# Quantised attention: the absolute value of every fourth gap on VectorE instead of ScalarE

## The chip, the cores and the metric

One core of a Trainium2 chip runs the whole program. The metric is device time in microseconds of one execution; the median of three runs is compared. PE is TensorE's matmul queue, PEld its weight loads, DVE is VectorE, ACT is ScalarE, POOL is GpSimd, SP issues the DMAs.

## What is computed

The model has four layers; the change lies in the third, an attention with quantised operands, 16 heads of 32 dimensions, 4096 queries against 4096 keys:

```python
q = _fq_sym(q, axis=-1)
k = _fq_sym(k, axis=-1)
v = _fq_sym(v, axis=2)
attn = jnp.einsum('bhqd,bhkd->bhqk', q, k)
attn = jax.nn.softmax(attn.astype(jnp.float32), axis=-1)
attn = _fq_unsigned(attn, axis=-1)      # max over a row / 255, round, clip
out = jnp.einsum('bhqk,bhkd->bhqd', attn, v)
```

For the quantisation of the probabilities and the softmax each query needs its largest score over all keys before the exponentials are taken.

## The kernel before

`quantised_attention` (line 1675) works head by head (`each_head`, line 1732): a body ahead of the first head, a loop of 15 heads, and the last one. A head has 128 steps (`STEPS`): two passes of 2048 queries, each over 32 tiles of 128 keys in two halves of 1024 queries. Two kinds of work run side by side in a step.

The main work of step n: TensorE multiplies scores (`score`, line 1967, two matmuls of 512 columns into a bank pair `ps_s[n % 2]`), ScalarE takes the exponential (`exponential`, line 2029, 128x1024), VectorE rounds it to levels two steps behind (`round_step`, line 2102), and TensorE weighs the values and sums the exponentials for two steps at once, four steps behind (`weigh`, lines 1981 and 1985).

The side work looks for the largest scores in advance, at 80 steps' distance (`SIDE_AHEAD`): in the steps 0 to 47 for the head itself, from 48 on for the next head. One side item handles 128 queries against a pair of key chunks of 512. The keys were turned into sums and differences beforehand, so max(a, b) = 0.5 * |a - b| + 0.5 * (a + b), up to the scale. TensorE makes the difference, called the gap (`gap`, line 1936, into the one bank `ps_side[0]`), and the sum (`total_of_pair`, line 1948, into `ps_side[1]`). ScalarE takes the absolute value of the gap (`distance`, line 2041) into one of two tiles `gaps` in SBUF. VectorE joins both and takes the maximum (`largest`: a memset, line 2088, that carries a wait, and the custom reduction of line 2090, which also issues an accumulator read into `part_peak`).

What sets the order: each engine has one queue in program order, written out by hand. TensorE, for a pair of steps n and n + 1 (lines 1990 to 1999): scores n and n + 1, total n, gap n + 1, weighing, total n + 1, gap n + 2. ScalarE: `distance(n)`, then `exponential(n)`. VectorE, in iteration n: `largest(n - 1)`, then `round_step(n - 2)`. Semaphores: `gap_full` and `sum_full` are raised by TensorE; `gap_used` is raised when the absolute value is done, and both the next gap matmul (line 1935) and `largest` (line 2086) wait for it; `sum_used` is raised when `largest` is done, and the next total (line 1947) waits for it. The score of step n waits for the exponential of step n - 2 (line 1964).

All eight PSUM banks are taken: four for the scores, two for the side work, one each for the weighed values and the sums. In the body ahead of the first head there are 80 side items and no main work; there odd items use the idle score banks.

Of the kernel before, what the change touches and what calls it, by code (L numbers as in the profile page):

```python
# [8 lines left out]
ALU = mybir.AluOpType  # L9
ACT = mybir.ActivationFunctionType  # L10
AX = mybir.AxisListType
# [1450 lines left out]
def query_heads(nc, x, wq, bq, q_int, q_step, values, v_inv_row, v_int, qT, k_int, k_step, key_buffers):  # L1462
# [4 lines left out]
    with ExitStack() as ctx:  # L1467
# [55 lines left out]
        def _(pool):  # L1523
            make_permutation(pool, ident, False, consts)
            pool.memset(ones[:], 1.0).then_inc(consts, 1)
            pool.memset(key_buffers[2][:, :, PARTS:PAD_COLS], 0.0)
            for t in range(TILES):
# [142 lines left out]
SIDE_AHEAD = STEPS - PASS_PEAKS + EARLY  # L1670
SIDE_FROM = STEPS
PAD_COLS = 128


def quantised_attention(nc, q_int, q_step, k_int, k_step, v_int, qT, kT, inv_rows, key_buffers, totals, inverses, mixed_out):

    with ExitStack() as ctx:
# [7 lines left out]
        gaps = [sb(f"x_gaps{n}", [P, CHUNK]) for n in range(2)]  # L1685
# [5 lines left out]
        minus_peak = sb("x_minus_peak", [P, PASS_TILES, 1])  # L1691
        q_cols = sb("x_q_cols", [P, PASS_TILES, PAD_COLS], BF16)
        k_aug = sb("x_k_aug", [AUG, ROWS], BF16)
# [9 lines left out]
        ps_side = [ps(f"x_ps_side{n}", [P, CHUNK]) for n in range(2)]  # L1703
# [10 lines left out]
        gap_full, sum_full = sem("x_gap_full"), sem("x_sum_full")  # L1714
        gap_used, sum_used = sem("x_gap_used"), sem("x_sum_used")
# [134 lines left out]
        def _(pool):  # L1850
# [4 lines left out]
            pool.memset(v_h[:], 1.0)  # L1855
            pool.memset(q_cols[:, :, AUG:PAD_COLS], 0.0)
            pool.drain().then_inc(consts, 1)
# [150 lines left out]
        @block.scalar  # L2008
        def _(act):
            act.sem_inc(exp_ready, 2)  # L2010
            act.sem_inc(gap_used, SIDE_FROM)

            def body(h, next_head, this_head):
                before = h * (PASSES * PASS_PEAKS)

                def take_sums(s):

                    act.wait_ge(weighed, h * (STEPS // PAIRED) + ((s + 1) * STEPS_PER_PASS + RING) // PAIRED)

                    act.wait_ge(out_stored, h * (PASSES * 16) + s * 16 + 32)  # L2020
                    act.activation(weighed_sum[:], ps_o[:], ACT.Copy)
                    act.activation(exp_sum[:], ps_d[:], ACT.Copy)
                    act.drain().then_inc(sums_taken, 1)

                def exponential(n):
                    act.wait_ge(scored, h * STEPS + n + 2)
                    act.wait_ge(weighed, h * (STEPS // PAIRED) + n // PAIRED + 1)
                    kt = n % STEPS_PER_PASS // 2
                    act.activation(expd[n % RING][:], ps_s[n % 2][:], ACT.Exp, bias=LN_P_LEVELS,  # L2029
                                   scale=k_step_h[:, kt:kt + 1]).then_inc(exp_ready, 1)  # L2030

                def distance(n):
                    item = side_item(before, n, next_head, this_head)
                    if item is None:
                        return
                    g, _, count = item
                    act.wait_ge(gap_full, count + 1)
                    if not this_head:
                        act.wait_ge(sum_used, count - 1)
                    bank = ps_s[0][:, 0:CHUNK] if not this_head and g % 2 else ps_side[0][:]  # L2040
                    act.activation(gaps[g % 2][:], bank, ACT.Abs).then_inc(gap_used, 1)  # L2041

                for n in range(STEPS):
                    distance(n)
                    if this_head:
                        if n % STEPS_PER_PASS == SUM_LAG:
                            take_sums(n // STEPS_PER_PASS - 1)
                        exponential(n)
                if not next_head:
                    take_sums(PASSES - 1)  # L2050
            each_head(act, body, lambda: act.wait_ge(consts, 1))

        @block.vector
        def _(dve):
            dve.sem_inc(weighed, (RING - TAIL) // PAIRED)
            dve.sem_inc(rounded, TAIL)
            dve.sem_inc(sum_used, SIDE_FROM)
            dve.sem_inc(out_stored, 32)

            def body(h, next_head, this_head):  # L2060
                before = h * (PASSES * PASS_PEAKS)

                def take_keys(of, half):

                    if not this_head:
                        dve.wait_ge(consts, 1)
                    tiles = slice(half * (TILES // 2), (half + 1) * (TILES // 2))
                    if half:
                        dve.wait_ge(exp_ready, h * STEPS + 2)
                        dve.wait_ge(weighed, h * (STEPS // PAIRED) + RING // PAIRED)  # L2070
                    elif this_head:
                        dve.wait_ge(exp_ready, h * STEPS + STEPS * 3 // 4 + 2)
                        dve.wait_ge(weighed, h * (STEPS // PAIRED) + (STEPS * 3 // 4 + RING) // PAIRED)
                    dve.tensor_copy(v_h[:, tiles, :], v_int[:, tiles, bass.ds(of * Q_DIM, Q_DIM)])
                    dve.tensor_copy(k_step_h[:, tiles].rearrange("p (t a) -> p t a", a=1), k_step[:, tiles, bass.ds(of, 1)])
                    dve.drain().then_inc(keys_ready, 1)

                def largest(n):

                    item = side_item(before, n, next_head, this_head)  # L2080
                    if item is None:
                        return
                    g, _, count = item
                    s, at = g // PASS_PEAKS, g % PASS_PEAKS
                    tile, pair = s * PASS_TILES + at % PASS_TILES, at // PASS_TILES
                    dve.wait_ge(gap_used, count + 1)
                    dve.wait_ge(sum_full, count + 1)
                    dve.memset(waited[:, n:n + 1], 0.0)  # L2088
                    bank = ps_s[0][:, CHUNK:2 * CHUNK] if not this_head and g % 2 else ps_side[1][:]
                    dve.tensor_tensor_reduce(larger[g % 2][:], bank, gaps[g % 2][:], 0.5, LOWEST, ALU.add, ALU.max,  # L2090
                                             part_peak[:, tile, pair:pair + 1]).then_inc(sum_used, 1)
                    if at == PASS_PEAKS - 1:
                        tiles = slice(s * PASS_TILES, (s + 1) * PASS_TILES)
                        dve.drain()
                        dve.tensor_reduce(peak[s][:], part_peak[:, tiles, :], AX.X, ALU.max, negate=True)
                        dve.drain().then_inc(peak_ready, 1)  # L2096

                def round_step(n):
                    step = h * STEPS + n
                    dve.wait_ge(exp_ready, step + 3)  # L2100
                    dve.wait_ge(weighed, h * (STEPS // PAIRED) + (n + RING - LEVEL_RING) // PAIRED + 1)
                    dve.tensor_scalar(levels[n % LEVEL_RING][:], expd[n % RING][:], ROUNDER, ROUNDER, ALU.add,  # L2102
                                      ALU.subtract).then_inc(rounded, 1)

                def invert_totals(turn):

                    dve.wait_ge(total_in, turn * 16 + 32)
                    dve.reciprocal(inverse[:], total[:]).then_inc(inverse_ready, 1)

                def scale_pass(turn):  # L2110

                    dve.wait_ge(inverse_wide_in, turn * 16 + 32)
                    dve.tensor_tensor(weighed_sum[:], weighed_sum[:], exp_sum[:], ALU.mult).then_inc(out_ready, 1)

                for n in range(STEPS + ROUND_LAG):

                    largest(n - 1)
                    if this_head and n >= ROUND_LAG:
                        round_step(n - ROUND_LAG)
                    if n == STEPS // 8 and this_head:  # L2120
                        take_keys(h, 1)
                    if n == STEPS * 7 // 8 and next_head:
                        take_keys(h + 1, 0)

                    for s in range(PASSES):
                        if this_head and n == s * STEPS_PER_PASS + INVERT_AT:
                            invert_totals(h * PASSES + s - 1)
                        if this_head and n == s * STEPS_PER_PASS + SCALE_AT:
                            scale_pass(h * PASSES + s - 1)
                if not next_head:  # L2130
                    invert_totals(h * PASSES + PASSES - 1)
                    scale_pass(h * PASSES + PASSES - 1)
            each_head(dve, body)
# [412 lines left out]
```

## Time and profile before

| what | us |
|---|---|
| median of 3 runs (lowest, highest) | 6706.47 (6705.43, 6711.04) |
| the profiled execution | 6713.05 |
| its span | 6711.3 |
| attention, first to last exponential | 2152.1 to 5557.1 |
| absolute values on ScalarE in the profile | 2008 of 595 ns, and 40 from the score banks |
| mean granted TensorE clock, share of full | 0.945 |

The busy share of an engine is an average over the whole program. In the attention stage the timeline is to be read by the starts of instructions: the records of neighbours overlap, so the distance from one start to the next tells what an instruction costs its queue, and its duration tells when its result is there. A bracket behind a row tells how long the engine was idle ahead of it and which instruction ended that.

### The profile page before, as it was taken

Reading aid. Unit: us, or ns where it says so; the run is one execution under the profiler, and the core shown is the slowest. Engines: PE = TensorE matmul, PEld = TensorE weight load, DVE = VectorE, ACT = ScalarE, POOL = GpSimd, SP = SyncE. Lnnn points to the kernel's source line nnn. Section 1 sums busy time; section 2 is a strip of 40 time slices with the busy share of each in tenths; the row PEclk is TensorE's granted clock in tenths of the full one; section 3 lists DMA queues with packets and bytes.
Section 4 is the critical chain, followed back from the end, with each engine's and each line's share of the span. In section 5 each row is a group of like instructions: output and inputs, shape, how many; then the busy total and the mean of one; then the engine's idle time right before and its main releaser. Section 6 shows DMA issues by size and latency. Waiting matters only on the chain. (4 is left out here: it accounts for less than half of the span.)

```text
span 6711.3 us, 98710 instructions
## 1 busy us (share of the span) xinstructions
PE 5995.2 (89%) x27490; PEld 2194.5 (33%) x27490; DVE 4171.7 (62%) x11082; ACT 3603.8 (54%) x4948; POOL 963.5 (14%) x886
## 2 busy tenths in 40 slices
PE   8888687787867999999999999999999996999999
PEld 3444233333322222223222222222222223444444
DVE  5666533314577888888888888888888873112211
ACT  1000002201105999999998999899998992110110
POOL 3333200000171102110111111110111000000000
PEclk9999898998989999999999999999999998999999
DMA  2222210133233111101110111101110102000000
GB/s 67 67 67 66 76 65 16 39 106 101 55 87 54 22 25 27 23 20 25 26 23 20 26 25 27 22 21 25 25 23 20 24 17 99 25 19 31 25 6 13
DMA packets 327970, 260.17 MB, mean 39 GB/s; under 512 B 224502, under 2 KB 241174, under 8 KB 327336
## 3 DMA queue, kind: packets, MB, share of 16 engines
q1 hardware_dynamic: 327464, 254.19, 15.4%
q8 instruction: 223, 3.65, 0.2%
q14 instruction: 283, 2.32, 0.1%
HBM read 159.12 MB, written 52.02 MB: 31 GB/s over the span
## 5 line engine op out<-in xcount | busy, mean ns | idle before, releaser
L2029 ACT ACTIVATE x_expd<-x_ps_s,x_k_step_h 128x1024 f32<-128x1024 f32 x2048 | 2281.1, 1116 | 22.9 <-PE x_ps_s L1967 11.9
L2102 DVE TENSOR_SCALAR x_levels<-x_expd 128x1024 bf16<-128x1024 f32 x2048 | 1514.6, 741 | 40.8 <-ACT x_expd L2029 32.1
L2090 DVE CUSTOM_DVE_ANT_0 x_larger<-x_ps_side,x_gaps 128x512 bf16<-128x512 f32 x2008 | 1386.2, 690 | 35.1 <-PE x_ps_side L1948 22.5
L2041 ACT ACTIVATE x_gaps<-x_ps_side 128x512 f32<-128x512 f32 x2008 | 1194.7, 595 | 176.4 <-PE x_ps_side L1936 158.8
L1967 PE MATMUL x_ps_s<-x_q_aug,x_k_aug 102*128 102x512 bf16 x4096 | 1094.0, 387 | 54.4 <-ACT x_expd L2029 53.3
L1985 PE MATMUL x_ps_d<-x_expd,x_ones 128*32 128x512 f32 x8208 | 1096.6, 612 | 0.0
L1948 PE MATMUL x_ps_side<-x_k_peak,x_q_peak 96*128 96x512 bf16 x2008 | 800.4, 399 | 76.7 <-DVE x_part_peak L2090 71.4
L1936 PE MATMUL x_ps_side<-x_k_peak,x_q_peak 96*128 96x512 bf16 x2008 | 782.6, 390 | 76.7 <-issue 54.9
L282 PE MATMUL a_ps_y<-a_kv,a_g 128*128 128x512 f32 x1280 | 610.7, 636 | 80.2 <-DVE a_prod L381 79.5
L1948 PEld LDWEIGHTS x_ps_side<-x_k_peak,x_q_peak 96*128 96x128 bf16 x2008 | 194.7, 97 | 1298.5 <-DVE x_part_peak L2090 1218.5
L1967 PEld LDWEIGHTS x_ps_s<-x_q_aug,x_k_aug 102*128 102x128 bf16 x4096 | 394.9, 99 | 604.9 <-ACT x_expd L2029 281.4
L2358 PE MATMUL f_ps_b<-f_b_t,f_inner 128*128 128x512 f32 x1024 | 448.5, 601 | 0.8 <-ACT f_inner L2397 0.8
L2397 ACT ACTIVATE f_inner<-f_ps_a,f_bias_a 128x512 f32<-128x512 f32 x128 | 88.0, 687 | 670.2 <-PE f_ps_a L2347 670.1
L2088 DVE MEMSET x_waited<- 128x1 f32 x2048 | 120.8, 59 | 520.5 <-PE x_ps_side L1948 505.5
L2347 PE MATMUL f_ps_a<-f_hT,f_a_t 128*128 128x512 f32 x1024 | 440.8, 592 | 0.0
L2470 DVE SCALAR_TENSOR_TENSOR f_out<-f_ps_b,f_mask,f_out 128x512 f32<-128x512 f32 x32 | 24.0, 751 | 667.4 <-PE f_ps_b L2358 667.4
L1981 PE MATMUL x_ps_o<-x_levels,x_v_h 128*32 128x512 bf16 x4104 | 416.8, 396 | 0.6 <-DVE x_levels L2102 0.6
L1867 POOL TENSOR_TENSOR x_minus_peak<-x_peak,q_step 128x16 f32<-128x16 f32 x32 | 7.3, 229 | 2826.7 <-DVEq L2096 2826.7
L282 PEld LDWEIGHTS a_ps_y<-a_kv,a_g 128*128 128x128 f32 x1280 | 260.3, 206 | 425.7 <-issue 321.2
L324 ACT ACTIVATE a_qT<-a_ps_q 128x512 f32<-128x512 f32 x32 | 19.2, 599 | 527.9 <-PE a_ps_q L270 527.9
L381 DVE TENSOR_TENSOR a_prod<-a_ps_y,a_qT 128x512 f32<-128x512 f32 x256 | 172.6, 683 | 208.6 <-PE a_ps_y L282 208.4
L1985 PEld LDWEIGHTS x_ps_d<-x_expd,x_ones 128*32 128x32 f32 x8208 | 254.3, 110 | 97.1 <-issue 7.6
(303 smaller groups left out, 5379.0 us busy)
## 6 DMA issues: line engine op xcount, KB each, us to landing
a_x<-in_x SPq DMA_DIRECT2D x64, 256.0 KB, 3.4
x_q_peak<-qT SPq DMA_DIRECT2D x32, 384.0 KB
x_k_aug<-kT SPq DMA_DIRECT2D x32, 384.0 KB
x_exp_sum<-inverses SPq DMA_DIRECT2D x33, 256.0 KB
a_c<-in_ctx SPq DMA_DIRECT2D x32, 256.0 KB, 3.8
a_graw<-kernel_padded SPq DMA_DIRECT2D x32, 256.0 KB, 3.9
base<-a_x SPq DMA_DIRECT2D x32, 256.0 KB, 2.9
hidden<-a_hid SPq DMA_DIRECT2D x32, 256.0 KB, 2.9
```

Of the source, the lines that this page charges most:

```text
L282: m = pe.matmul(ps_y[n % 4][:], g_t[u][:, (to - frm) * P:(to - frm + 1) * P], kv[u][:, frm, half * 512:(half + 1) * 512], start=(frm == 0) ...
L1936: pe.matmul(side_bank(0, g), q_peak[:, tile * P:(tile + 1) * P], k_peak[0:PARTS, (2 * pair + 1) * CHUNK:(2 * pair + 2) * CHUNK], start=Tru ...
L1948: pe.matmul(side_bank(1, g), q_peak[:, tile * P:(tile + 1) * P], k_peak[0:PARTS, 2 * pair * CHUNK:(2 * pair + 1) * CHUNK], start=True, sto ...
L1967: m = pe.matmul(ps_s[n % 2][:, c * CHUNK:(c + 1) * CHUNK], k_aug[:, kt * P:(kt + 1) * P], q_aug[0:AUG, q0:q0 + CHUNK], start=True, stop=True)
L1981: pe.matmul(ps_o[at, :], v_h[:, kt, :], levels[(n + j // 2) % LEVEL_RING][:, cols], start=(kt == 0), stop=(kt == TILES - 1))
L1985: m = pe.matmul(ps_d[at, :], ones[:], expd[(n + j // 2) % RING][:, cols], start=(kt == 0), stop=(kt == TILES - 1))
L2029: act.activation(expd[n % RING][:], ps_s[n % 2][:], ACT.Exp, bias=LN_P_LEVELS, scale=k_step_h[:, kt:kt + 1]).then_inc(exp_ready, 1)
L2041: act.activation(gaps[g % 2][:], bank, ACT.Abs).then_inc(gap_used, 1)
L2090: dve.tensor_tensor_reduce(larger[g % 2][:], bank, gaps[g % 2][:], 0.5, LOWEST, ALU.add, ALU.max, part_peak[:, tile, pair:pair + 1]).then_ ...
L2102: dve.tensor_scalar(levels[n % LEVEL_RING][:], expd[n % RING][:], ROUNDER, ROUNDER, ALU.add, ALU.subtract).then_inc(rounded, 1)
L2347: m = pe.matmul(ps_a[n % 2][:], a_t[e][:, k, f * P:(f + 1) * P], hT[u][:, k, :], start=(k == 0), stop=(k == KT - 1))
L2358: m = pe.matmul(bank[:], inner[e][:, f, r * P:(r + 1) * P], b_t[e][:, f, :], start=(f == 0), stop=(f == FF_BLOCKS - 1))
```

## The change

A constant is added. `distance` leaves out every item whose number g leaves 3 when divided by 4, and `largest` does the absolute value of those itself, as a maximum over a dimension of one with the absolute value applied to the input, from the same bank into the same tile, raising the same semaphore; then it waits for that semaphore as for any other item. The body ahead of the first head keeps all of its items on ScalarE (`this_head` is false there). Since g = n + 80 modulo 128, the items are those of the steps 3, 7, 11 and so on.

```diff
+GAPS_ON_DVE = 4
...
                     g, _, count = item
+                    if this_head and g % GAPS_ON_DVE == 3:
+                        return
                     act.wait_ge(gap_full, count + 1)
...
                     tile, pair = s * PASS_TILES + at % PASS_TILES, at // PASS_TILES
+                    if this_head and g % GAPS_ON_DVE == 3:
+                        dve.wait_ge(gap_full, count + 1)
+                        dve.tensor_reduce(gaps[g % 2][:], ps_side[0][:].rearrange("p (n a) -> p n a", a=1), AX.X, ALU.max,
+                                          apply_absolute_value=True).then_inc(gap_used, 1)
                     dve.wait_ge(gap_used, count + 1)
                     dve.wait_ge(sum_full, count + 1)
```

## Rows read from the trace of the kernel before

**Rows 1.** The page's first part: busy us, share of the span, instructions.

```profile
span 6711.3 us, 98710 instructions
...
PE 5995.2 (89%) x27490; PEld 2194.5 (33%) x27490; DVE 4171.7 (62%) x11082; ACT 3603.8 (54%) x4948; POOL 963.5 (14%) x886
```

**Rows 2.** The view by tile, x_expd: ns min/median/max, first and last start.

```profile
L2029 ACT ACTIVATE x_expd<-x_ps_s,x_k_step_h x2048: 1102/1115/1155, 2152.1 to 5557.1; 128x1024 f32<-128x1024 f32 x187
```

**Rows 3.** ACT's timeline in a regular stretch: start, duration in us, instruction.

```profile
4212.75 1.11 ACT L2029 ACTIVATE x_expd<-x_ps_s,x_k_step_h 128x1024 f32<-128x1024 f32 x1
4213.77 0.59 ACT L2041 ACTIVATE x_gaps<-x_ps_side 128x512 f32<-128x512 f32 x1
4214.24 1.12 ACT L2029 ACTIVATE x_expd<-x_ps_s,x_k_step_h 128x1024 f32<-128x1024 f32 x1
4215.29 0.60 ACT L2041 ACTIVATE x_gaps<-x_ps_side 128x512 f32<-128x512 f32 x1
...
4274.91 0.59 ACT L2041 ACTIVATE x_gaps<-x_ps_side 128x512 f32<-128x512 f32 x1
4275.39 1.12 ACT L2029 ACTIVATE x_expd<-x_ps_s,x_k_step_h 128x1024 f32<-128x1024 f32 x1
```

**Rows 4.** PE's timeline over one pair of steps.

```profile
4002.21 0.39 PE L1948 MATMUL x_ps_side<-x_k_peak,x_q_peak 96*128 96x512 bf16 x1
4002.43 0.38 PE L1936 MATMUL x_ps_side<-x_k_peak,x_q_peak 96*128 96x512 bf16 x1
4002.74 0.40 PE L1981 MATMUL x_ps_o<-x_levels,x_v_h 128*32 128x512 bf16 x4
...
4003.93 0.39 PE L1948 MATMUL x_ps_side<-x_k_peak,x_q_peak 96*128 96x512 bf16 x1
4004.16 0.38 PE L1936 MATMUL x_ps_side<-x_k_peak,x_q_peak 96*128 96x512 bf16 x1
4004.38 1.03 PE L1967 MATMUL x_ps_s<-x_q_aug,x_k_aug 102*128 102x512 bf16 x4
4005.26 0.39 PE L1948 MATMUL x_ps_side<-x_k_peak,x_q_peak 96*128 96x512 bf16 x1
```

**Rows 5.** DVE's timeline over the same pair; the bracket is idle time and what ended it.

```profile
4002.07 0.69 DVE L2102 TENSOR_SCALAR x_levels<-x_expd 128x1024 bf16<-128x1024 f32 x1
4002.74 0.06 DVE L2088 MEMSET x_waited<- 128x1 f32 x1
4002.78 0.69 DVE L2090 CUSTOM_DVE_ANT_0 x_larger<-x_ps_side,x_gaps 128x512 bf16<-128x512 f32 x1
...
4003.39 0.69 DVE L2102 TENSOR_SCALAR x_levels<-x_expd 128x1024 bf16<-128x1024 f32 x1
4004.46 0.06 DVE L2088 MEMSET x_waited<- 128x1 f32 x1 [0.38 <-PE x_ps_side L1948]
```

**Rows 6.** DVE's groups by line and shape: busy us, mean ns, idle before.

```profile
L1169 DVE TENSOR_REDUCE k_peak<-k_ps_k 128x16 f32<-128x512 f32 x32 | 22.1, 691 | 129.9 <-PE k_ps_v L1339 129.9
...
L1181 DVE TENSOR_SCALAR q_int<-k_ratio 128x512 bf16<-128x512 f32 x32 | 13.7, 427 | 2.4
...
L2095 DVE TENSOR_REDUCE x_peak<-x_part_peak 128x16 f32<-128x64 f32 x32 | 7.0, 219 | 3.1
```

**Rows 7.** The timeline where a total waits for DVE's accumulator read.

```profile
4289.17 0.08 DVE L2090 DVE_READ_ACCUMULATOR2_ANT x_part_peak<- 128x1 f32 x1
...
4289.30 0.39 PE L1948 MATMUL x_ps_side<-x_k_peak,x_q_peak 96*128 96x512 bf16 x1 [0.48 <-DVE x_part_peak L2090]
```

**Rows 8.** Stretches: us, busy us of PE, PEld, DVE, ACT, POOL, then PEclk, DMA, GB/s.

```profile
4202.00:4216.00 14.00, 12.34 (x71) 3.60 (x67) 9.10 (x29) 12.24 (x17) 0.00 (x0) 0.88 0.01 2
...
4290.00:4340.00 50.00, 42.45 (x252) 11.84 (x244) 36.33 (x102) 40.38 (x53) 10.18 (x6) 0.90 0.05 17
```

## The prediction

> **What bounds the kernel now.** The page's busy shares come first [rows 1]: TensorE 89%, VectorE 62%, ScalarE 54% of a span of 6711.3 us. They are averages over stages, so the view by tile says where the attention stage lies: its 2048 exponentials run from 2152.1 to 5557.1 us [rows 2], and in that stretch alone the change does anything. The chain of waits is of no use here, as it follows only the stage after it; the timeline of each engine is.
>
> ScalarE first [rows 3]. Exponentials and absolute values take turns without a waiting bracket. From the absolute value at 4213.77 to the one at 4274.91 lie 20 pairs of steps, 3.057 us each. Start to start, an exponential takes 1.02 or 1.05 us and an absolute value 0.47 or 0.48, and in every second step the 0.51 that the pair has left. So ScalarE looks like the bound, and taking every fourth absolute value from it looks like a gain of half a microsecond in the 6.11 us of four steps.
>
> TensorE next [rows 4]. In one pair the starts are: total 4002.21, gap 4002.43, weighing 4002.74, total 4003.93, gap 4004.16, four score matmuls 4004.38, next total 4005.26. Each 512-column matmul holds the next for 0.22, the weighing for 1.19, and no row has a waiting bracket. Only the 0.31 from the first gap to the weighing is 0.09 longer than its like. TensorE therefore fills its 3.05 us too: its own work is at least 2.96 per pair, and whatever makes it stand still in order is paid in full.
>
> VectorE last [rows 5]: rounding to memset 0.67, memset to comparison 0.04, comparison to rounding 0.61, so 1.32 a step. It has 0.38 idle once in two steps, ahead of the comparison of an odd step, waiting for a total that stands behind the weighing on TensorE. Two engines are full and the third has 0.76 free in four steps.
>
> **What is moved.** In the bodies with a head of their own, 15 x 32 + 12 = 492 absolute values leave ScalarE and come to VectorE; the 80 items ahead of the first head stay. No DMA and no SP or POOL instruction moves.
>
> *Cost of one on VectorE.* The trace of before has no reduction over a dimension of one. The nearest row is a reduction of the same 128x512 f32 from the same kind of memory, 691 ns [rows 6]; 16 results come out there instead of 512. Its short relative, 64 elements in 219 ns, gives (691 - 219) / 448 = 1.05 ns per element. I take 0.69. Below: if two elements went per turn, as in the 427 ns row of the same size. Above: if 512 results cost a second pass, 0.69 + 512 x 1.05 ns = 1.23.
>
> A rule of the Trainium skill ("VectorE: DVE Perf Modes", The perf-mode tier table) gives a reduction the base rate alone, one element per cycle, wherever its operands lie; by it the lower value falls away, and the sum is that of 0.69 and not the one 108 us less that 0.43 would give.
>
> *Waits.* The comparison behind it now waits for VectorE's own result. A release by VectorE reaches its waiter 0.05 after the end: the accumulator read ends at 4289.25 and the total starts at 4289.30 [rows 7]. So an item holds VectorE 0.69 + 0.05 = 0.74, and four steps need 4 x 1.32 + 0.74 = 6.02 of 6.11. By its sum alone VectorE just fits.
>
> *Where it stands in the queues* decides. Item 3 of four is odd. VectorE's order there is comparison 2, rounding 1, absolute value 3, comparison 3. TensorE's order is total 2, gap 3, weighing, total 3, gap 4, scores 4 and 5. Gap 4 writes the one bank that absolute value 3 reads (line 1935 waits for it), and scores 4 and 5 with all that follows stand behind gap 4. Before, ScalarE did absolute value 3 beside the weighing, long before gap 4. After, the way from total 2 to gap 4 is:
> - total start to comparison start 0.57 (4003.93 to 4004.46, and 0.04) [rows 4, 5]
> - comparison 0.61, rounding 0.67 [rows 5]
> - absolute value 0.69 [rows 6], release 0.05 [rows 7]
>
> Together 2.59 us. TensorE needs 4004.16 - 4002.21 = 1.95 for the same way [rows 4]. It stands still for 0.64 us, once in four steps, and total 2 itself starts the way, so running ahead earlier does not help. VectorE's idle 0.38 lies behind the absolute value, ahead of comparison 3, and shortens nothing. ScalarE's half microsecond becomes waiting time; its relief is costed at nothing, since TensorE covers it, and would be worth at most the 0.09 per pair if TensorE had that to give.
>
> *How often.* Along ScalarE's timeline 23 of a head's 32 groups of four lie in the regular pattern of [rows 3]. About 4 lie where the granted clock is at its 1.2 GHz level after a pause (0.88 on average over 14 us [rows 8]); there TensorE's 1.95 becomes nearly 3.9, which covers the way, so they cost nothing. About 4 lie near the end of a head and the start of the next, where TensorE is busy only 42.45 of 50 us [rows 8] and waits for VectorE; there the full 0.74 counts. The last item of a head has no gap behind it in its body: nothing. Per head 23 x 0.64 + 4 x 0.74 = 17.7 us, in 15 heads 265; the last head has 11 regular groups, 7. Sum +272 us.
>
> The profiled execution took 6713.05 us, 1.74 around its span, and is 6.6 above the median of 6706.47. 6713 + 272 - 6.6 = 6978, rounded to 6980. With the lower value for the operation (0.43) a regular group costs 0.38 and another 0.48: 15 x (23 x 0.38 + 4 x 0.48) + 4 = 164, or 6870. With 1.23 they cost 1.18 and 1.28: 497, or 7203.
>
> **Rivals.**
>
> *TensorE's full queue is only paced by ScalarE* (not slower). If its own work in four steps were at most 6.11 - 0.64 = 5.47, the stop would be made up, and the next bound is VectorE's 6.02: 0.09 x 356 regular groups = 32 us less, 6675. For it speaks that ScalarE is full as well, so that spacing alone cannot tell who paces whom. Against it: the starts [rows 4] leave only 0.09 in a pair that could be pacing, so the own work is some 5.9. A rule of the Trainium skill stands on this side ("Perfetto Trace Analysis", Identifying the Most-Contended Engine): occupancy is a fair measure for Vector and Scalar, while matmul busy share says little of how full TensorE is. By that rule alone the fullest engine goes from ScalarE's 6.11 to VectorE's 6.02; the start spacing, which is not the busy share, is why I follow it little. Chance 0.06.
>
> *The stop is made up and VectorE's hand-overs eat the 0.09*: within 0.2% of 6706. For: VectorE's sum is 6.02 of 6.11. Against: the same spacing. Chance 0.06.
>
> *The reduction pays per result*: 1.23 us each, 7203 as above. For: no row has as many results as elements. Against: 64 elements and 16 results cost hardly more than the time of their elements at the slope of the long one. Chance 0.10.
>
> *The stops bring the clock down.* A pause of TensorE is followed by a spell at 1.2 GHz in some places of the trace: 0.88 over 14 us is 2 x 0.12 x 14 = 3.4 us of it, which costs some 1.7. One more per head makes 26 us (7005), one per regular group 605 (7585). Against: around the 0.48 us stop at 4289.30 [rows 7] the matmul still takes 0.39, as at the full level, and a regular group would stop no longer than that pause and a little. Chance 0.08.
>
> **How the numbers follow.** The forecast has 0.70. The range goes from 6870, the forecast with the cheapest price of the operation, to 7160, which takes in the smaller clock case and a price between 0.69 and 1.23; left out are the two cases without a loss and most of the dear reduction, under 0.2 together. A measurement here tells about 0.2% (13 us) from no change. Faster by more 0.06, within it 0.06, slower 0.88.
>
> **What would show it.** Right: 492 reductions near 0.69; TensorE's gap matmul (line 1936) waiting about half a microsecond for VectorE once in four steps; four regular steps at 6.7 to 6.8 us; ScalarE with some half a microsecond and more idle ahead of the absolute value that follows; the granted clock as before. Wrong: no new wait at line 1936, or a period of 6.1 or less (TensorE had room); reductions over 1 us (the price); matmuls of 0.6 in the regular stretches (the clock).

## The result and the profile after

The change makes the kernel slower: a median of 6922.97 us (6917.67 to 6931.51, 4 runs) against 6705.95 (6695.47 to 6711.04), a ratio of 1.0327 with a 95% interval of 1.0309 to 1.0345. The forecast was 6980; the loss is 217 us where 274 were expected.

The page of the changed kernel answers to [rows 1]. ScalarE is less busy by 234 us, VectorE more by 280, TensorE has as many instructions and its share falls:

```profile
span 6916.0 us, 98230 instructions
...
PE 6005.2 (87%) x27490; PEld 2214.2 (32%) x27490; DVE 4451.7 (64%) x11574; ACT 3369.8 (49%) x4456; POOL 969.9 (14%) x886
```

Three of its costliest groups hold the change (line, engine, operation, count, busy us, mean ns, idle time ahead and what ended most of it):

```profile
L2044 ACT ACTIVATE x_gaps<-x_ps_side 128x512 f32<-128x512 f32 x1516 | 902.6, 595 | 665.5 <-PE x_ps_side L1937 659.2
...
L1937 PE MATMUL x_ps_side<-x_k_peak,x_q_peak 96*128 96x512 bf16 x2008 | 779.2, 388 | 320.5 <-DVE x_gaps L2091 245.5
...
L2091 DVE TENSOR_REDUCE x_gaps<-x_ps_side 128x512 f32<-128x512 f32 x492 | 336.0, 683 | 0.0
```

The 492 absolute values cost VectorE 683 ns each. TensorE's gap matmul now waits for VectorE, and ScalarE's freed time has turned into waiting for that same matmul: 665 us idle ahead of its absolute values, where there were 176. The same two groups on the page of before:

```profile
L2041 ACT ACTIVATE x_gaps<-x_ps_side 128x512 f32<-128x512 f32 x2008 | 1194.7, 595 | 176.4 <-PE x_ps_side L1936 158.8
...
L1936 PE MATMUL x_ps_side<-x_k_peak,x_q_peak 96*128 96x512 bf16 x2008 | 782.6, 390 | 76.7 <-issue 54.9
```

One regular group of four on TensorE's timeline, to be laid beside [rows 4]:

```profile
4024.95 0.39 PE L1937 MATMUL x_ps_side<-x_k_peak,x_q_peak 96*128 96x512 bf16 x1 [0.42 <-DVE x_gaps L2091]
...
4029.08 0.39 PE L1949 MATMUL x_ps_side<-x_k_peak,x_q_peak 96*128 96x512 bf16 x1
...
4029.62 0.40 PE L1982 MATMUL x_ps_o<-x_levels,x_v_h 128*32 128x512 bf16 x4
...
4030.81 0.39 PE L1949 MATMUL x_ps_side<-x_k_peak,x_q_peak 96*128 96x512 bf16 x1
4031.61 0.39 PE L1937 MATMUL x_ps_side<-x_k_peak,x_q_peak 96*128 96x512 bf16 x1 [0.41 <-DVE x_gaps L2091]
```

From waiting gap to waiting gap lie 6.66 us where four steps took 6.11. Behind the total of 4030.81 the gap starts 0.80 later; in [rows 4] the same distance is 0.23. The stop is thus 0.57, of which the bracket shows 0.41, since the record of the total before it runs on (4030.81 + 0.39 = 4031.20). VectorE in the same group, beside [rows 5]:

```profile
4029.65 0.69 DVE L2097 CUSTOM_DVE_ANT_0 x_larger<-x_ps_side,x_gaps 128x512 bf16<-128x512 f32 x1
4030.27 0.08 DVE L2097 DVE_READ_ACCUMULATOR2_ANT x_part_peak<- 128x1 f32 x1
4030.27 0.69 DVE L2109 TENSOR_SCALAR x_levels<-x_expd 128x1024 bf16<-128x1024 f32 x1
4030.87 0.68 DVE L2091 TENSOR_REDUCE x_gaps<-x_ps_side 128x512 f32<-128x512 f32 x1
4031.60 0.69 DVE L2097 CUSTOM_DVE_ANT_0 x_larger<-x_ps_side,x_gaps 128x512 bf16<-128x512 f32 x1
```

The way can be read off from total to gap: total 4029.08, comparison 4029.65 (0.57), rounding 4030.27 (0.62), absolute value 4030.87 (0.60), gap 4031.61 (0.74), in all 2.53.

Attention as a whole, from the first exponential to the last, grew from 3405.0 us [rows 2] to 3628.7 in the profiled executions, by 223.7; the rest of the program, which the change does not touch, was 19 shorter in the later one.

### The profile page after: what moved, and what is told of

Same layout as the page of the kernel before. It is cut to its first block and busy times, and to the rows that moved or that the text cites. A ratio compares the mean times of both kernels' runs of the same rounds, so it can differ in the third digit from the quotient of the medians.

```text
span 6916.0 us, 98230 instructions
## 1 busy us (share of the span) xinstructions
PE 6005.2 (87%) x27490; PEld 2214.2 (32%) x27490; DVE 4451.7 (64%) x11574; ACT 3369.8 (49%) x4456; POOL 969.9 (14%) x886
## 5 line engine op out<-in xcount | busy, mean ns | idle before, releaser
L2030 ACT ACTIVATE x_expd<-x_ps_s,x_k_step_h 128x1024 f32<-128x1024 f32 x2048 | 2230.1, 1114 | 23.4 <-PE x_ps_s L1968 18.4
L2044 ACT ACTIVATE x_gaps<-x_ps_side 128x512 f32<-128x512 f32 x1516 | 902.6, 595 | 665.5 <-PE x_ps_side L1937 659.2
L1968 PE MATMUL x_ps_s<-x_q_aug,x_k_aug 102*128 102x512 bf16 x4096 | 1075.9, 383 | 39.3 <-ACT x_expd L2030 38.1
L1949 PEld LDWEIGHTS x_ps_side<-x_k_peak,x_q_peak 96*128 96x128 bf16 x2008 | 194.0, 97 | 1159.0 <-DVE x_part_peak L2097 1048.9
L1937 PEld LDWEIGHTS x_ps_side<-x_k_peak,x_q_peak 96*128 96x128 bf16 x2008 | 196.7, 98 | 526.0 <-DVE x_gaps L2091 383.4
L2091 DVE TENSOR_REDUCE x_gaps<-x_ps_side 128x512 f32<-128x512 f32 x492 | 336.0, 683 | 0.0
```

The source lines that it names most:

```text
L1937: pe.matmul(side_bank(0, g), q_peak[:, tile * P:(tile + 1) * P], k_peak[0:PARTS, (2 * pair + 1) * CHUNK:(2 * pair + 2) * CHUNK], start=Tru ...
L1949: pe.matmul(side_bank(1, g), q_peak[:, tile * P:(tile + 1) * P], k_peak[0:PARTS, 2 * pair * CHUNK:(2 * pair + 1) * CHUNK], start=True, sto ...
L1968: m = pe.matmul(ps_s[n % 2][:, c * CHUNK:(c + 1) * CHUNK], k_aug[:, kt * P:(kt + 1) * P], q_aug[0:AUG, q0:q0 + CHUNK], start=True, stop=True)
```

## The experiments

Each was timed against the kernel before on its own chip; its median there was 6699.99 for the first four and 6706.51 for the others.

**The absolute value ahead of the rounding.** The wait for `gap_full` and the reduction leave `largest` for a function of their own, called for the item after it, so that VectorE's order becomes comparison 2, absolute value 3, rounding 1, comparison 3:

```diff
...
                     largest(n - 1)
+                    absolute(n)
                     if this_head and n >= ROUND_LAG:
                         round_step(n - ROUND_LAG)
```

> The changed kernel, but VectorE takes the absolute value of item 3 ahead of rounding 1 instead of behind it. Theory (the gap matmul of the next item stands behind the absolute value, and TensorE with it): the way from total 2 to gap 4 loses the rounding of 0.6 and falls under the 1.95 that TensorE needs, so the wait at the gap matmul goes from 0.57 to about nothing. What is left is the wait for the comparison, which comes later: some 0.2 in four steps. Four regular steps at 6.3 us (before 6.11, after 6.67), in all about 6800. Rival (VectorE is simply full, the place does not matter): 6.67 as after, 6923.

Measured: 6764.57, a ratio of 1.0092 (1.0067 to 1.0117). TensorE's rows, then VectorE's, of one regular group:

```profile
3616.57 0.39 PE L1949 MATMUL x_ps_side<-x_k_peak,x_q_peak 96*128 96x512 bf16 x1
...
3621.35 0.39 PE L1949 MATMUL x_ps_side<-x_k_peak,x_q_peak 96*128 96x512 bf16 x1
3621.57 0.38 PE L1937 MATMUL x_ps_side<-x_k_peak,x_q_peak 96*128 96x512 bf16 x1
...
3622.77 0.39 PE L1949 MATMUL x_ps_side<-x_k_peak,x_q_peak 96*128 96x512 bf16 x1
```

```profile
3620.81 0.69 DVE L2107 TENSOR_REDUCE x_gaps<-x_ps_side 128x512 f32<-128x512 f32 x1
3621.41 0.68 DVE L2114 TENSOR_SCALAR x_levels<-x_expd 128x1024 bf16<-128x1024 f32 x1
3622.02 0.68 DVE L2093 CUSTOM_DVE_ANT_0 x_larger<-x_ps_side,x_gaps 128x512 bf16<-128x512 f32 x1
```

The gap matmul stands 0.22 behind its total again, with no bracket: its bank is free when TensorE comes to it. From total to total, 3616.57 to 3622.77, lie 6.20 us. The same operations on the same engines, in another order, cost 65 us and not 217. The regular groups make up 32 of the 65 (356 groups of 0.09); part of the rest lies at the ends of the heads (table at the end of this section).

**The load alone.** ScalarE keeps all absolute values; VectorE does a reduction as large, from a tile of its own, where the change put it (the two tiles `spare` are new, and the first is filled once at the start):

```diff
...
+                    if this_head and g % 4 == 3:
+                        dve.tensor_reduce(spare[1][:], spare[0][:].rearrange("p (n a) -> p n a", a=1), AX.X, ALU.max,
+                                          apply_absolute_value=True)
                     dve.wait_ge(gap_used, count + 1)
```

> The kernel before, ScalarE takes all absolute values; VectorE does an idle reduction of the same size from SBUF to SBUF at the place where the change put it, and no one waits for its result. Theory: the load alone makes the comparison of the odd item late by about 0.1 to 0.2 in four steps; 6.25 us per four steps and about 6780 in all. Rival (the load on VectorE is the whole cost): 6.67 and 6923. Rival (VectorE's idle time takes it up): 6.11 and 6706.

Measured: 6766.61, 1.0098 (1.0073 to 1.0123). VectorE, and TensorE with it:

```profile
3621.65 0.68 DVE L2090 TENSOR_REDUCE x_spare<-x_spare 128x512 f32<-128x512 f32 x1
3622.26 0.69 DVE L2096 CUSTOM_DVE_ANT_0 x_larger<-x_ps_side,x_gaps 128x512 bf16<-128x512 f32 x1
3622.87 0.08 DVE L2096 DVE_READ_ACCUMULATOR2_ANT x_part_peak<- 128x1 f32 x1
```

```profile
3616.81 0.39 PE L1949 MATMUL x_ps_side<-x_k_peak,x_q_peak 96*128 96x512 bf16 x1
...
3622.03 1.03 PE L1968 MATMUL x_ps_s<-x_q_aug,x_k_aug 102*128 102x512 bf16 x4
3623.01 0.39 PE L1949 MATMUL x_ps_side<-x_k_peak,x_q_peak 96*128 96x512 bf16 x1
```

Again 6.20 us (3616.81 to 3623.01). The accumulator read ends at 3622.95, 0.92 after the scores started; without it the total would follow them after 0.88, as in [rows 4], so TensorE waits 0.1. In the kernel before there is nothing to spare at this point: the read ends at 4005.20, and the total that its release lets start begins at 4005.26, just when the scores leave TensorE.

```profile
4005.12 0.08 DVE L2090 DVE_READ_ACCUMULATOR2_ANT x_part_peak<- 128x1 f32 x1
...
4005.26 0.10 PEld L1948 LDWEIGHTS x_ps_side<-x_k_peak,x_q_peak 96*128 96x128 bf16 x1 [0.35 <-DVE x_part_peak L2090]
```

VectorE's idle time ahead of the odd comparison takes up most of the load. By the sum of 6.02 in 6.11 it would have taken up all of it; but what counts is that one pause and not the sum over four steps. From rounding to comparison lie 1.11 us in [rows 5] (4003.39 and 4004.46 + 0.04); the rounding needs 0.61 of them (3621.41 to 3622.02 in the first experiment), so 0.50 is free, and the reduction holds VectorE for 0.61 (3621.65 to 3622.26). The 0.09 is also all that the first experiment had left in a regular group. Set against these two runs, the change's 0.56 in four steps is 0.09 of load and 0.47 of place.

**The relief alone.** Nothing is added to VectorE, and 511 of 512 columns of every fourth absolute value are left out:

```diff
-                    act.activation(gaps[g % 2][:], bank, ACT.Abs).then_inc(gap_used, 1)
+                    if this_head and g % 4 == 3:
+                        act.activation(gaps[g % 2][:, 0:1], bank[:, 0:1], ACT.Abs).then_inc(gap_used, 1)
+                    else:
+                        act.activation(gaps[g % 2][:], bank, ACT.Abs).then_inc(gap_used, 1)
```

> The kernel before, but ScalarE takes of every fourth gap the absolute value of the first column alone (the other 511 columns of that tile are left as they were, which is left out of the computation); nothing is added to VectorE. Theory (TensorE is full): next to nothing, 6.05 to 6.11 us per four steps, 6680 to 6710 in all. Rival (ScalarE paces the others): some 0.33 less in four steps, 5.78, and 6580.

Measured: 6691.49, 0.9979 (0.9964 to 0.9993). ScalarE's timeline:

```profile
3570.64 0.60 ACT L2044 ACTIVATE x_gaps<-x_ps_side 128x512 f32<-128x512 f32 x1 [0.46 <-PE x_ps_side L1936]
...
3575.21 0.16 ACT L2042 ACTIVATE x_gaps<-x_ps_side 128x1 f32<-128x1 f32 x1
3575.26 1.12 ACT L2029 ACTIVATE x_expd<-x_ps_s,x_k_step_h 128x1024 f32<-128x1024 f32 x1
3576.74 0.60 ACT L2044 ACTIVATE x_gaps<-x_ps_side 128x512 f32<-128x512 f32 x1 [0.36 <-PE x_ps_side L1936]
```

Between two like absolute values (3570.64 to 3576.74) lie 6.10 us. What the short operation spares, ScalarE waits ahead of the next gap matmul, 0.36 us. Full as ScalarE's queue looks, it does not pace the regular steps: relief of every fourth absolute value, at no price, is worth 0.2%, and none of it there.

**Even items.** As many reductions, on items with a 2 in place of the 3:

```diff
-                    if this_head and g % GAPS_ON_DVE == 3:
+                    if this_head and g % GAPS_ON_DVE == 2:
```

(in both places)

> The changed kernel with the items whose number leaves 2 instead of 3: as many reductions, but even items. Theory: behind an even item stands no weighing between its total and the next gap, so TensorE comes to the gap matmul sooner and stands still longer, some 0.95 in four steps in place of 0.57: 7.05 us and about 7060 in all. Rival (the load on VectorE is what counts): 6.67 and 6923 as after.

Measured: 7253.71, 1.0816 (1.0789 to 1.0843). TensorE near the end of a head (the first two rows) and in a regular group:

```profile
3126.02 0.61 PE L1937 MATMUL x_ps_side<-x_k_peak,x_q_peak 96*128 96x512 bf16 x1 [2.13 <-DVE x_gaps L2091]
3126.56 0.62 PE L1982 MATMUL x_ps_o<-x_levels,x_v_h 128*32 128x512 bf16 x4
...
3586.38 0.39 PE L1949 MATMUL x_ps_side<-x_k_peak,x_q_peak 96*128 96x512 bf16 x1
3587.58 0.39 PE L1937 MATMUL x_ps_side<-x_k_peak,x_q_peak 96*128 96x512 bf16 x1 [0.82 <-DVE x_gaps L2091]
...
3593.47 0.39 PE L1949 MATMUL x_ps_side<-x_k_peak,x_q_peak 96*128 96x512 bf16 x1
```

The regular group is the expected one, 7.09 us: 1.20 from total to gap, a stop of 0.97. The sum was far off: it had left out the ends of the heads. There VectorE's roundings, which take longer while GpSimd works on the next keys (2.00 us at 3123.37, where a regular one takes 0.69), lie in the same way; a pause of 2.13 us follows, and TensorE goes on with matmuls of 0.61, the 1.2 GHz level. The stretch of that head from 3119 to 3131 us shows a granted clock of 0.73 (columns as in [rows 8]):

```profile
3119.00:3131.00 12.00, 8.81 (x42) 2.37 (x41) 9.61 (x20) 6.15 (x9) 6.85 (x4) 0.73 0.01 2
```

**The absolute value taken twice.** The first result goes into a new tile, `spare`:

```diff
...
                         dve.wait_ge(gap_full, count + 1)
+                        dve.tensor_reduce(spare[:], ps_side[0][:].rearrange("p (n a) -> p n a", a=1), AX.X, ALU.max,
+                                          apply_absolute_value=True)
                         dve.tensor_reduce(gaps[g % 2][:], ps_side[0][:].rearrange("p (n a) -> p n a", a=1), AX.X, ALU.max,
```

> The changed kernel, each moved absolute value taken twice on VectorE, the first time into a tile that no one reads. Theory: the second one lengthens the way from total 2 to gap 4 by its start-to-start cost of 0.61 and TensorE's stop at the gap matmul with it: 7.28 us in four steps and some 215 to 250 more than after, 7140 to 7175. Rival (part of the way is hidden behind VectorE's idle 0.38): 7.0 and about 7050.

Measured: 7240.26, 1.0795 (1.0774 to 1.0816).

```profile
3544.13 0.39 PE L1950 MATMUL x_ps_side<-x_k_peak,x_q_peak 96*128 96x512 bf16 x1
...
3545.85 0.39 PE L1950 MATMUL x_ps_side<-x_k_peak,x_q_peak 96*128 96x512 bf16 x1
3547.26 0.39 PE L1938 MATMUL x_ps_side<-x_k_peak,x_q_peak 96*128 96x512 bf16 x1 [1.01 <-DVE x_gaps L2094]
...
3551.39 0.39 PE L1950 MATMUL x_ps_side<-x_k_peak,x_q_peak 96*128 96x512 bf16 x1
```

The distance from total to gap goes from 0.80 to 1.41, the whole of a second reduction's 0.60, and the group to 7.26 us: nothing of a longer way is hidden. The total is above what was expected by some 65 us. That lies at the ends of the heads, as with the even items: they grew by 141 us in the profiled execution, and by 34 with the change itself.

**Every eighth gap** (`GAPS_ON_DVE = 8`).

> The changed kernel with every eighth gap instead of every fourth. Theory: each moved item costs 0.56 by itself, so the groups of four with one take 6.67 and the others 6.11; about 110 over before, 6810. Rival (a queue that fills up over several steps): less than half of the cost, since the other steps drain it; under 6760.

Measured: 6797.65, 1.0132 (1.0112 to 1.0152): 91 us, 42% of the 217. The gap matmul behind a moved item stops as before:

```profile
3545.60 0.39 PE L1937 MATMUL x_ps_side<-x_k_peak,x_q_peak 96*128 96x512 bf16 x1 [0.42 <-DVE x_gaps L2091]
```

The price is paid item by item: from 3844.64 to 3851.31 and on to 3857.41, the starts of like exponentials, lie 6.67 us for a group with a moved item and 6.10 for the next one without. In the regular steps the groups between neither save it up nor pay it back. The total is 19 us under the 110 that were expected and less than half of 217; the ends of the heads did not grow at all here.

**The gap between the scores.** TensorE's order is changed for the gaps that wait:

```diff
                         score(n)
+                        if n and n % GAPS_ON_DVE == 0:
+                            gap(n)
                         score(n + 1)
...
                     total_of_pair(n + 1)
-                    gap(n + 2)
+                    if not this_head or (n + 2) % GAPS_ON_DVE:
+                        gap(n + 2)
```

> The changed kernel, but TensorE issues the gap matmul that waits for VectorE (of the steps 4, 8, ...) behind the first of the two scores of its step pair instead of ahead of both. Theory: the score needs no VectorE result and fills 0.44 of the stop; the stop falls to some 0.1 to 0.2, while ScalarE gets that gap later; 6.45 to 6.55 us in four steps, about 6870. Rival (it is not the place in TensorE's queue): 6.67 and 6923 as after.

Measured: 6891.39, 1.0278 (1.0257 to 1.0299).

```profile
3543.25 0.38 PE L1949 MATMUL x_ps_side<-x_k_peak,x_q_peak 96*128 96x512 bf16 x1
...
3545.19 0.60 PE L1968 MATMUL x_ps_s<-x_q_aug,x_k_aug 102*128 102x512 bf16 x2
3545.77 0.39 PE L1937 MATMUL x_ps_side<-x_k_peak,x_q_peak 96*128 96x512 bf16 x1
3545.99 0.60 PE L1968 MATMUL x_ps_s<-x_q_aug,x_k_aug 102*128 102x512 bf16 x2
...
3549.79 0.38 PE L1949 MATMUL x_ps_side<-x_k_peak,x_q_peak 96*128 96x512 bf16 x1
```

The first two score matmuls now run while VectorE works, the gap stands 0.58 behind them where two matmuls take 0.44, and the group (3543.25 to 3549.79) is 6.54. So the stop shrank to 0.14, yet the group gained only 0.13 of 0.43: VectorE's comparison and ScalarE get their inputs later, and what follows is later with them. The next total starts at 3546.51, 0.08 after the second scores would let it, on the release of the comparison; the next gap at 3546.85, 0.34 behind that total in place of 0.22, on ScalarE's absolute value; and the following total is 0.11 late, since a score waits for an exponential. Together that is 0.31. The queue position matters, as theory had it, and moving the waiter is the lesser cure.

**The middle of a head alone.** The items of steps 19 to 107 (353 of the 492: 23 in each of 15 heads, 8 in the last):

```diff
-                    if this_head and g % GAPS_ON_DVE == 3:
+                    if this_head and 19 <= n <= 107 and g % GAPS_ON_DVE == 3:
```

(in both places)

> The changed kernel with the moved items in the steps 19 to 107 of a head alone; the steps near its start and end are as before. Theory: each of these 352 items costs 0.56, about 197 over before, 6897; the items near the ends of a head make up the rest of the change's 217, which is less than the 44 that the prediction gave them. Rival (the ends carry a large part): under 6860.

Measured: 6898.87, 1.0287 (1.0262 to 1.0312), 192 us over before: 0.54 for each of the 353. About 25 us are left for the other 139 items, which lie near the ends of the heads. The two intervals together leave this difference uncertain by some 20; the profiled executions agree with it, with attention at 3602.1 us here and 3628.7 with the change.

The profiled executions also show where each version's time went. The table has the sum over 15 heads of two stretches, by the starts of the exponentials, as a difference from before (one execution each, so a few us mean nothing):

| version | step 20 to 108 of a head (2061 before) | step 108 to step 20 of the next (1176 before) |
|---|---|---|
| the change | +182 | +34 |
| ahead of the rounding | +40 | +20 |
| load alone | +44 | +11 |
| relief alone | +1 | -14 |
| even items | +340 | +211 |
| taken twice | +379 | +141 |
| every eighth | +96 | 0 |
| between the scores | +165 | +17 |
| middle of a head | +191 | +1 |

## Why the prediction came out as it did

The mechanism of the stop was right. The new wait of the gap matmul for VectorE is there, in the place and with the successors that were named, and the three experiments on place (ahead of the rounding, even items, between the scores) move it in the regular groups as the queues say. That ScalarE does not set the pace is shown by the relief alone: 6.10 us per group without the work of the fourth absolute value. That TensorE does is read from its starts without a waiting bracket and from the stop, which was paid in full; once in two steps VectorE's release comes at the same moment (4005.26, at the load alone), and which of the two would pace that point by itself was not separated. The two rivals in which the stop is made up fall with it.

The Trainium skill's rule that was put on the side of the first ("Perfetto Trace Analysis", Identifying the Most-Contended Engine) does not hold here as the prediction read it: by occupancy ScalarE was the fuller of ScalarE and VectorE, and a group should have dropped to VectorE's 6.02. The measured 6.67 decides against it, since TensorE, whose busy share the rule sets aside, had a full queue by its starts.

The rival of a price per result falls too: 683 ns against the 690 taken. The Trainium skill's base rate for a reduction ("VectorE: DVE Perf Modes", The perf-mode tier table) agrees: two elements per turn would have given something like the 427 ns of [rows 6].

The rival of the clock does not hold for the change itself. The mean granted clock is 0.955 where it was 0.945, and the regular groups show matmuls of 0.38 to 0.40 us. With the even items longer stops came near the ends of the heads, and there the lower level followed.

Three sizes were off, all of them too large:

- *The step from rounding to absolute value* in the way of 2.59 us. The prediction took 0.67, the distance from a rounding to the memset behind it. But that memset waits: in [rows 4] and [rows 5] it starts 0.53 after the total, in the even step (4002.21 to 4002.74) as in the odd one (4003.93 to 4004.46), and no bracket shows it in the even step because the record of the rounding runs on to 4002.76. A reduction follows a rounding after 0.60, so the way is 2.53, and the stop 0.57 where 0.64 stood. The group grew by 0.56. Over 356 groups that is 199 us instead of 228.
- *VectorE's 1.32 a step*, for the same reason. Where the total is there in time, a comparison starts 0.61 after the rounding (3621.41 to 3622.02), so a step needs 2 x 0.61 = 1.22, and four with the moved item 4 x 1.22 + 0.73 = 5.6 of 6.11, not 6.02. The forecast did not use this sum; the bounds of the first two rivals, 6675 and "within 0.2%", did.
- *The 0.74 for each of four items near the ends of a head*, 44 us in all. The middle alone leaves some 25. In one head's end, between the exponential of step 112 and the first of the next head, the time did not grow at all: 36.42 us before, 36.34 after, although gap matmuls wait 1.2 us there. The same stretch of all 15 heads took 551 us before and 547 after. Of the 34 us in the table 8 lie ahead of it, in one regular group a head, and 30 behind it, in the first 20 steps of the next head. What came back is visible in the clock. Before, the 10 us from step 112 on held a spell at the lower level, behind a pause of 2.24 us; after, the pause there is 1.90 and the clock stays up. (The length of the pause alone does not decide: at 3252.38 the same pause of 1.90 is followed by matmuls of 0.61.) The stretches, and TensorE's row that ends the pause, of before and then of after:

```profile
2974.86:2985.13 10.27, 7.90 (x42) 2.12 (x41) 8.56 (x22) 6.34 (x10) 8.58 (x14) 0.83 0.00 0
```

```profile
2979.02 0.39 PE L1948 MATMUL x_ps_side<-x_k_peak,x_q_peak 96*128 96x512 bf16 x1 [2.24 <-DVE x_part_peak L2090]
```

```profile
3018.70:3028.41 9.71, 6.46 (x42) 2.02 (x41) 9.10 (x21) 5.75 (x8) 8.59 (x14) 1.00 0.00 1
```

```profile
3022.59 0.39 PE L1949 MATMUL x_ps_side<-x_k_peak,x_q_peak 96*128 96x512 bf16 x1 [1.90 <-DVE x_part_peak L2097]
```

How much of the missing 19 us is this and how much is GpSimd's work running beside a later VectorE was not separated; it stays open.

The period of 6.7 to 6.8 us was near: 6.67 was measured. ScalarE's idle time ahead of the absolute value behind a moved one is 1.00 us, at the upper end of "half a microsecond and more": the half microsecond that the move spares and the stop come together there.

```profile
4032.04 0.60 ACT L2044 ACTIVATE x_gaps<-x_ps_side 128x512 f32<-128x512 f32 x1 [1.00 <-PE x_ps_side L1937]
```

No version here that computes everything beats the kernel before. With all 492 moved, the least that was paid was 0.9%, and what the move could buy, ScalarE's relief, is 0.2%.

## What to carry to other kernels

When work moves to an engine with spare time, follow the release of its buffer: who stands behind the waiter in the waiter's queue, and what stands ahead of the moved work in the new one. Here, in a regular group, the spare time took up six sevenths of the load, and five sixths of the loss came from one rounding that stood ahead of the moved operation; of the whole loss it was seven tenths (152 of 217 us). Judge an engine by the distances from start to start in a regular stretch, but look whether a start keeps a fixed distance to another engine's instruction: then it is a wait, even where no bracket shows it. And test the worth of a relief by shortening the operation in place before looking for another engine to take it.

## What the runs showed of the hardware

- A maximum over a dimension of one with the absolute value applied costs VectorE 683 ns for 128x512 f32 from a matmul's bank, 512 results and all; the reduction to 16 results took 691.
- Behind a rounding of 0.69 the next VectorE instruction starts after 0.60 (a reduction) or 0.61 (a comparison), before the record of the rounding ends.
- An instruction that waits for its own engine's result pays 0.12: the comparison starts 0.73 after the start of the reduction that it waits for, 0.05 after its end, and 0.61 after the start of the one that it does not wait for (3621.65 to 3622.26 with the load alone).
- Spells at the lower clock level near the ends of the heads come and go: pauses of 2.24 and 2.13 us were followed by one in the rows shown; after the change one pause of 1.90 was not (3022.59), and another of the same length was (3252.38).
